# Graph attention on one core: exponent shifted by a bound from the layer norm, head in three stages of tiles, mean of rows on VectorE later, stores behind the last load

### What does this kernel compute?

```python
h = jnp.maximum(_layernorm(x, axis=-1), 0.0)
H = h @ W_fc + b_fc
s_src = H @ w_att[:d]
s_dst = H @ w_att[d:]
scores = s_src[:, None] + s_dst[None, :] + b_att
scores = jnp.where(adj > 0, scores, -1.0e9)
alpha = softmax(scores, axis=1)
return x + alpha @ H
```

### Which lines change?

The shift of the exponent is no longer the largest dot of all rows but a bound on it, -5.7 (|v+|^2 + 1), from the fixed norm of a normalised row, so no weight waits for all rows. The head is done in three stages, tiles 0 to 3, 4 to 15 and 16 to 31, each with its own moments, dots, exponential and split, with masks and statistics put between the steps. `x` is loaded in three transfers, the last one behind the third unit. The vectors of `b_fc` and `w_att` are loaded to one partition and spread by a matmul. The sum of normalised rows moves from TensorE's head to VectorE in the first eight units of group 1. The stores of blocks 0 to 6 move from ScalarE's queue to SyncE's, behind the last load; products and results of a group stand at other units.

```diff
-MAX_SPREAD = 40.0
+MAX_SPREAD = 60.0
 
...
 def _(sp):
-    for k in range(CHUNKS):
-        tiles = slice(k * PER, (k + 1) * PER)
+    for k in range(2):
+        tiles = slice(*STAGES[k])
         sp.dma_start(x_sb[:, tiles, :], x_v[:, tiles, :]).then_inc(x_landed[k], 16)
...
+        if n == 2:
+            tiles = slice(*STAGES[2])
+            sp.dma_start(x_sb[:, tiles, :], x_v[:, tiles, :]).then_inc(x_landed[2], 16)
+    for k in range(BLOCKS - 1):
+        sp.wait_ge(results_ready, k + 1)
+        rows = slice(k * PER, (k + 1) * PER)
+        sp.dma_start(out_v[:, rows, :], x_sb[:, rows, :]).then_inc(out_stored, 16)
+    for m in range(1, PER, 2):
+        row = (BLOCKS - 1) * PER + m
+        sp.wait_ge(last_results_ready, m + 1)
+        sp.dma_start(out_v[:, row, :], x_sb[:, row, :]).then_inc(out_stored, 16)
...
+    pool.wait_ge(a_cols_landed, 16)
+    nc.gpsimd.tensor_copy(a_wide[:], a_cols[:].unsqueeze(2).to_broadcast([P, 2, P])).then_inc(a_wide_ready, 1)
...
+    for k, (t0, t1) in enumerate(STAGES):
+        tiles = slice(t0, t1)
+        pool.wait_ge(w_ready, k + 1)
+        nc.gpsimd.tensor_copy(w_cols[:, tiles, 0], w_j[:, tiles]).then_inc(pool_chain, 1)
...
+        nc.gpsimd.tensor_tensor(w_cols[:, tiles, 2], w_rest[:, tiles], w_cols[:, tiles, 1], ALU.subtract).then_inc(w_cols_ready, 1)
...
+    act.dma_start(line[:, 0:D], b_fc.unsqueeze(0)).then_inc(line_landed, 16)
+    act.dma_start(line[:, D:3 * D], w_att.unsqueeze(0)).then_inc(line_landed, 16)
+    act.dma_start(line[:, 3 * D:3 * D + 1], b_att.unsqueeze(0)).then_inc(line_landed, 16)
     act.dma_start(w_sb[:], w_fc).then_inc(w_landed, 16)
-    act.dma_start(b_row[:], b_fc.partition_broadcast(P)).then_inc(b_landed, 16)
-    act.dma_start(a_row[:].rearrange("p c d -> p (c d)"), w_att.partition_broadcast(P)).then_inc(att_landed, 16)
-    act.dma_start(b_att_col[:], b_att.partition_broadcast(P)).then_inc(att_landed, 16)
-
-    for t in range(T):
-        if t % (2 * PER) == 0:
...
+    for k, (t0, t1) in enumerate(STAGES):
+        act.wait_ge(means_ready, k + 1)
+        for t in range(t0, t1):
+            nc.scalar.activation(relu[:, t, :], x_sb[:, t, :], ACT.Relu, bias=neg_mean[:, t:t + 1]).then_inc(relu_ready, 1)
+        if k == 0:
+            act.wait_ge(v_in_psum, 1)
+            nc.scalar.copy(v_rows[:].rearrange("p c d -> p (c d)"), ps_v).then_inc(v_rows_ready, 1)
+        act.wait_ge(d_ready, k + 1)
+        nc.scalar.activation(w_j[:, t0:t1], d_raw[:, t0:t1], ACT.Exp, bias=minus_bound[:]).then_inc(w_ready, 1)
+        act.wait_ge(w_over_std_ready, k + 1)
+        first, after = split_of(t0), split_of(t1 - 1) + 1
+        for u in range(first, after):
+            weigh(u)
+            if u > first:
+                take_high(u - 1)
+        take_high(after - 1)
+        if k == 0:
+            act.wait_ge(lines_in_psum, 1)
+            nc.scalar.copy(lines[:], ps_lines).then_inc(lines_ready, 1)
 
...
-        if g > 0:
-            for k in range(b0 - GROUPS[g - 1][1], b0):
-                act.wait_ge(results_ready, k + 1)
-                rows = slice(k * PER, (k + 1) * PER)
-                act.dma_start(out_v[:, rows, :], x_sb[:, rows, :]).then_inc(out_stored, 16)
...
+    for m in range(0, PER, 2):
...
+    def moments(k, last_stats):
+
+        tiles = slice(*STAGES[k])
+        link(last_stats)
+        link(nc.vector.tensor_tensor(neg_mean[:, tiles], stats[:, tiles, 4], stats[:, tiles, 1], ALU.add))
...
+        link(nc.vector.tensor_scalar(neg_mean[:, tiles], neg_mean[:, tiles], -0.5, None, ALU.mult))
+        dve.sem_inc(means_ready, 1)
+        link(nc.vector.tensor_tensor(var[:, tiles], var[:, tiles], mean_diff[:, tiles], ALU.add))
...
+        for i in range(9):
+            if i % 3 == 0:
...
+                step = nc.vector.scalar_tensor_tensor(out=rstd[:, tiles], in0=newton[:, tiles], scalar=1.5, in1=rstd[:, tiles],
+                                                      op0=ALU.add, op1=ALU.mult)
+            chain[0] += 1
+            step.then_inc(vector_chain, 1)
+            if k == 0 and i < 6:
+                stats_of(STAGES[1][0] + i)
+            elif k == 0 and i == 6:
+                dve.wait_ge(v_rows_ready, 1)
+                nc.vector.scalar_tensor_tensor(out=product[:], in0=v_rows[:, 1, :], scalar=0.0, in1=v_rows[:, 1, :],
+                                               op0=ALU.max, op1=ALU.mult, accum_out=dst_square[:])
+            elif k == 0:
+                dot_of(i - 7)
+            elif k == 1 and i < 8:
+                mask_quarter(2 + i // 4, i % 4)
+            elif k == 2 and i < 8:
+                mask_quarter(9 + i // 4, i % 4)
+            dve.wait_ge(vector_chain, chain[0])
+
+    def scores(k, last_dot):
+        tiles = slice(*STAGES[k])
+        link(last_dot)
+        nc.vector.tensor_tensor(d_raw[:, tiles], d_dot[:, tiles], rstd[:, tiles], ALU.mult).then_inc(d_ready, 1)
+
+    def row_weights(k):
+        tiles = slice(*STAGES[k])
+        dve.wait_ge(w_ready, k + 1)
+        nc.vector.tensor_tensor(w_over_std[:, tiles], w_j[:, tiles], rstd[:, tiles], ALU.mult).then_inc(w_over_std_ready, 1)
 
...
-        dve.wait_ge(x_landed[k], 16)
-        for t in range(k * PER, (k + 1) * PER):
-            last = nc.vector.bn_stats(stats[:, t, :], x_sb[:, t, :])
-        if k % 2 == 1:
...
-    dve.wait_ge(v_in_psum, 1)
...
-    for t in range(T):
-        dve.wait_ge(relu_ready, t + 1)
-        last = nc.vector.scalar_tensor_tensor(out=low[:, t, :], in0=relu[:, t, :], scalar=1.0, in1=v_rows[:, 1, :],
...
-    nc.vector.reduce_max(d_max[:], d_raw[:], AX_X).then_inc(d_max_ready, 1)
-    mask_quarter(0)
-    dve.wait_ge(d_max_row_ready, 1)
-    nc.vector.reduce_max(d_top[:], ps_d_max, AX_X).then_inc(d_top_ready, 1)
-    mask_quarter(1)
...
+    dve.wait_ge(x_landed[0], 16)
+    for t in range(0, 4):
+        last = stats_of(t)
+    moments(0, last)
+    nc.vector.tensor_scalar(minus_bound[:], dst_square[:], -HALF_NORM, -HALF_NORM, ALU.mult, ALU.add)
+    for t in range(2, 4):
+        last = dot_of(t)
+    scores(0, last)
+    mask_quarter(0, 0)
+    row_weights(0)
+    for i in range(1, 4):
+        mask_quarter(0, i)
     split(0)
     split(1)
     mask_unit(1)
+    for t in range(10, 16):
+        last = stats_of(t)
     split(2)
-    mask_unit(2)
+    moments(1, last)
+    for t in range(4, 16):
+        last = dot_of(t)
+    scores(1, last)
+    mask_unit(4)
+    row_weights(1)
     split(3)
-    mask_unit(3)
-
-    for n in range(MASKS, LAST):
+    mask_unit(5)
+    split(4)
+    mask_unit(6)
+    split(5)
+    for n in range(7, 9):
+        mask_unit(n)
+        for t in range(16 + 8 * (n - 7), 24 + 8 * (n - 7)):
+            last = stats_of(t)
+    moments(2, last)
+    for n in range(11, 15):
+        mask_unit(n)
+        for t in range(16 + 4 * (n - 11), 20 + 4 * (n - 11)):
+            last = dot_of(t)
+    scores(2, last)
+    mask_unit(15)
+    row_weights(2)
+    for u in range(6, 10):
+        split(u)
+        mask_unit(10 + u)
+
+    for n in range(20, LAST):
         g = UNITS[n][0]
         local = n - FIRST[g]
         mask_unit(n)
-        if n < len(SPLITS):
-            split(n)
...
-            dve.wait_ge(mean_in_psum, 1)
-            nc.vector.tensor_scalar(mean_wide[:], ps_mean.to_broadcast([P, P]), 1.0 / N, None,
...
+        if n in range(23, 23 + CHUNKS):
+            rows = x_sb[:, (n - 23) * PER:(n - 22) * PER, :]
+            link(nc.vector.tensor_tensor(rows, rows, b_row.unsqueeze(1).to_broadcast([P, PER, D]), ALU.add))
         if g == 1:
-            if local == 4:
+            if local < CHUNKS:
+                for i in range(PER):
+                    t = local * PER + i
+                    if local == 0:
+                        last = nc.vector.tensor_scalar(row_sum[:, i, :], relu[:, t, :], rstd[:, t:t + 1], None, ALU.mult)
+                    else:
+                        last = nc.vector.scalar_tensor_tensor(out=row_sum[:, i, :], in0=relu[:, t, :], scalar=rstd[:, t:t + 1],
+                                                              in1=row_sum[:, i, :], op0=ALU.mult, op1=ALU.add)
+                link(last)
+            if local == CHUNKS:
                 inverse_of(0)
-            if local in (6, 8, 10, 12):
-                result_of(0, (local - 6) // 2, results_ready)
+                nc.vector.memset(ones_over_n, 1.0 / N)
+                link(nc.vector.tensor_tensor(row_sum[:, 0:2, :], row_sum[:, 0:2, :], row_sum[:, 2:4, :], ALU.add))
+                nc.vector.tensor_tensor(row_sum[:, 0, :], row_sum[:, 0, :], row_sum[:, 1, :], ALU.add).then_inc(row_sum_ready, 1)
+            if local == 12:
+                dve.wait_ge(mean_in_psum, 1)
+                nc.vector.tensor_copy(mean_wide[:], ps_mean).then_inc(mean_wide_ready, 1)
+            if local == 14:
+                dve.wait_ge(mean_H_in_psum, 1)
+                link(nc.vector.tensor_copy(mean_H[:], ps_mean_H))
+            if local in (16, 18, 20, 22):
```

(172 more changed lines are left out.)

67 lines of the change are left out of this document (26 added, 41 removed).

### Where does the old version spend its time?

The page is one execution under the profiler, slowest core; times in us unless marked ns, Lnnn a source line. Parts: engine busy times, 40 slices in busy tenths (PEclk is TensorE's granted clock), DMA queues, the critical chain, the costliest instruction groups (busy, mean ns, idle before and its releaser), DMA issues.

```text
span 200.9 us, 2561 instructions
## 1 busy us (share of the span) xinstructions
PE 172.9 (86%) x929; PEld 124.0 (62%) x929; DVE 133.7 (67%) x326; ACT 31.7 (16%) x86; POOL 3.4 (2%) x19
## 2 busy tenths in 40 slices
PE   0200998799999999999999999999999999999950
PEld 0100997567667677676676776676576665778730
DVE  1778952989968887865454669886364555559751
ACT  2666000958610000000004000000000002100010
POOL 2000000200000000000000000000000000000000
PEclk9999999999999999999999999999999999999996
DMA  6899999999999999999999999999999999911111
GB/s 176 194 403 421 429 422 421 321 344 429 424 424 424 416 421 422 419 421 417 420 416 418 414 415 417 422 419 418 420 415 418 422 422 422 398 60 52 73 35 54
DMA packets 14414, 71.82 MB, mean 357 GB/s; under 512 B 1856, under 2 KB 2880, under 8 KB 9408
## 3 DMA queue, kind: packets, MB, share of 16 engines
q1 hardware_dynamic: 11952, 69.21, 84.7%
q10 hardware_dynamic: 2448, 2.43, 3.9%
HBM read 69.54 MB, written 2.10 MB: 357 GB/s over the span
## 4 chain that ended last, share of the span: by engine, by line
PE 85%; DVE 5%; DMA 4%; SPq 1%; ACT 1%; issue 1%; DVEq 0%
PE bank L623 33%; PE bank L629 30%; PE bank L645 10%; PE bank L599 7%; DMA x_sb<-x 4%; PE bank L669 4%; PE bank L659 1%; DVE stats L429 1%; SPq L230 1%; DVE x_sb L411 1%; DVE x_sb L419 0%; ACT weighted L312 0%; DVE rstd L453 0%; DVE newton L452 0%; DVE newton L451 0%
## 5 line engine op out<-in xcount | busy, mean ns | idle before, releaser
L374 DVE TENSOR_SCALAR mask<-ring 128x2048 fp32r<-128x2048 int32 (+1 forms) x70 | 75.5, 1102 | 43.5 <-PE bank L645 43.2
L623 PE MATMUL bank<-mask,high 128*128 128x512 f32 x256 | 79.2, 411 | 2.0 <-ACT high L317 2.0
L629 PE MATMUL bank<-mask,low 128*128 128x512 f32 x256 | 74.9, 394 | 0.0
L623 PEld LDWEIGHTS bank<-mask,high 128*128 128x128 f32 x256 | 46.2, 190 | 22.0 <-issue 10.7
L629 PEld LDWEIGHTS bank<-mask,low 128*128 128x128 f32 x256 | 48.6, 190 | 10.9
L330 ACT COPY sums_T<-bank 128x512 f32<-128x512 f32 x8 | 4.2, 597 | 130.5 <-PE bank L629 130.5
L599 PE MATMUL bank<-rstd,relu 128*128 128x1 f32 x64 | 13.8, 352 | 11.3 <-DVEq L455 11.3
L645 PE MATMUL bank<-mask,w_cols 128*32 128x512 bf16 x256 | 22.9, 394 | 0.0
L599 PEld LDWEIGHTS bank<-rstd,relu 128*128 128x128 f32 x64 | 13.7, 333 | 11.6 <-DVEq L455 11.6
L645 PEld LDWEIGHTS bank<-mask,w_cols 128*32 128x32 bf16 x256 | 4.3, 95 | 12.7 <-issue 12.7
L429 DVE BATCH_NORM_STATS2 stats<-x_sb 128x6 f32<-128x128 f32 x32 | 6.7, 279 | 6.9 <-DMA x_sb<-x 6.8
(11 more groups left out here) (75 smaller groups left out, 39.1 us busy)
## 6 DMA issues: line engine op xcount, KB each, us to landing
ring<-adj SPq DMA_DIRECT2D x39, 1024.0 KB, 12.2
ring<-adj SPq DMA_DIRECT2D x32, 768.0 KB, 10.2
x_sb<-x SPq DMA_DIRECT2D x8, 256.0 KB, 6.5
out<-x_sb ACTq DMA_DIRECT2D x7, 256.0 KB, 6.6
ring<-adj SPq DMA_DIRECT2D x4, 256.0 KB, 15.0
out<-x_sb ACTq DMA_DIRECT2D x4, 64.0 KB, 1.8
a_row<-w_att ACTq DMA_DIRECT2D x1, 128.0 KB, 7.6
w_T<-w_fc_t ACTq DMA_DIRECT2D x1, 64.0 KB, 3.9
```

The source lines that it names most:

```text
L374: nc.vector.tensor_scalar(mask[:, n % MASKS, 0:cols], ring[:, n % RING, 0:cols], 0.0, None, ALU.is_gt).then_inc(masks_ready, 1)
L623: nc.tensor.matmul(bank[:, b, :], high[:, t, :], mask[:, n % MASKS, cols], start=(t == 0), stop=False)
L629: last = nc.tensor.matmul(bank[:, b, :], low[:, t, :], mask[:, n % MASKS, cols], start=False, stop=(t == T - 1))
```

### What were the times without the change?

| | |
|---|---|
| median of 3 runs | 203.44 us (203.05 to 203.72) |
| the profiled execution: its time, its span | 202.71 us, 200.9 us |
| TensorE matmul busy | 172.9 us (86%) |
| VectorE busy | 133.7 us (67%) |
| ScalarE busy | 31.7 us (16%) |
| loading queue (x and adj) | 69.21 MB |
| masks of 128x1536 and 128x2048, each | 957 and 1225 ns |
| granted TensorE clock | full for all but the last stretch |

### What was predicted before the run?

The loads were taken to bind after the shorter head: last sums at 177 us, near 180 with 2 to 3 us of mask waits, then a 9.9 us tail, span about 189.5 and 2 us more: 191.5 us, range 187 to 197.

### Did it help?

| | before | changed |
|---|---|---|
| median of 4 runs | 203.25 us | 189.01 us |
| profiled execution: time, span | 202.71, 200.9 us | 189.04, 187.3 us |
| first sum of TensorE starts | 36.62 us | 12.48 us |
| TensorE matmul, VectorE busy | 172.9, 133.7 us | 164.5, 144.4 us |

The forecast was 191.5 us, range 187 to 197.

What follows compares the result with a forecast made beforehand.

Steps and rivals of the forecast that it cites:

- The start moves by about 22 us: TensorE's first sums, after four tiles instead of the whole head: start near 14 us instead of 36.62, about 22 us earlier.
- It does not come back whole, because the loads then bind: Loading queue after the shortened head: 69.21 MB at 411 to 419 GB/s, 165 us or so, ending at 168 to 171 us.
- Started at 14 us, TensorE's sums would end at 168 us, but for the loads: TensorE's sums over three stretches: 154.4 us of work, so a start at 14 us would end at 168 us.
- starving in the head: Slower side: interleaved VectorE work starves TensorE through the first group, stopping loads; about 205 us, chance of slower 0.02.
- Masks of the second group cost 2 to 3 us: Second group: 32 multiply-adds of about 0.34 us join VectorE's 0.96 us masks; TensorE's waits there add 2 to 3 us.
- The last load 4 us earlier, at 168 to 171 us, and the last sums 7 us behind it: End of loading: some 4 us earlier, at 168 to 171 us; VectorE's remaining masks and results put last sums at 177.

### Why the time came as predicted, and which steps of the sum did not

**The main cause.** The kernel is 14.2 us faster because TensorE's sums over the mask begin at 12.48 us instead of 36.62, once the shift of the exponent no longer needs all rows and the head's first stage has four tiles. What became of these 24.1 us can be read from the start of the denominators behind each pair of units: the lead is 22.5 us at the first pair, 15.5 at units 4 and 5, 14.8 at the end of group 0 and 13.2 at the last pair, and the tail is 0.4 us shorter. So 1.6 us went in the first pair (slow matmuls, and 0.86 us for the weights' columns from GpSimd), 7.0 in the second stage, 0.7 in the rest of group 0 and 1.6 in groups 1 and 2. That leaves 13.6 us, the difference of the two spans; the medians are 14.2 apart.

**"The start moves by about 22 us."** Right in kind and nearly in size: forecast 14 us, measured 12.48. The mean's matmuls are a part of this: the kernel before with one tile in that sum instead of 32 started its sums 5.0 us earlier and took 198.57 us, 4.8 less (3.6 between the traced executions). The remaining 9.4 us of the 14.2 are what all the rest added to that; the bound and the three stages were not run apart from each other.

**"It does not come back whole, because the loads then bind."** The mechanism was there, and in group 0 it takes back what is gained ahead of it. With the second stage's dots left out, units 4 and 5 ended 2.8 us earlier and the time was 189.1 us, the same; with TensorE's 4.5 us gap filled by matmuls, they ended 2.4 us earlier and the time was 189.25 us, the same. In both, and in the changed kernel, group 0 ends between 93.96 and 94.12 us. Without the dots the pairs from units 18 and 19 on come every 4.98 us on average, which is two loads of 1 MiB at 421 GB/s, where TensorE needs 4.43 us. The Trainium skill, "DMA: Bandwidth & Descriptors", section "Where 436 GB/s comes from", gives 435 GB/s as the ceiling of the on-chip memory's ports and 425 as measured for one load of 16 MB; the 417 to 422 GB/s of this trace agree with that. The same section has the DRAM side bind such loads at about 358 GB/s, which it works out as a stack's 716 GB/s over two cores; here only one core runs, the loads are not held to that, and the measurement decides.

**"Started at 14 us, TensorE's sums would end at 168 us, but for the loads."** This step failed, by 7 us. I took the 154.4 us of TensorE's gapless stream of before as its need after, and put the rest of the loss on the loads. With eight of the 72 loads left out, so that masks waited for TensorE and not for data, the denominators of the last pair still came at 175.19 us, and the kernel took 187.0 us. Loads and masks therefore took some 2 us, not the 11 to 12 of the forecast (9 for loads, 2 to 3 for masks); the rest had been lost before 36 us, where TensorE waited 4.5 us for the second stage and ran its next matmuls at half pace. I had named starving in the head only as the way to the slower side, and gave it nothing in the sum.

**The clock.** In the changed kernel TensorE is idle from 24.6 to 29.0 us, and the granted clock reads:

```profile
24.60:29.00 4.40, 0.00 (x0) 0.00 (x0) 3.02 (x6) 3.35 (x11) 1.53 (x4) 0.84 1.00 419
29.00:34.00 5.00, 4.95 (x12) 3.92 (x13) 4.93 (x8) 2.22 (x6) 0.00 (x0) 0.50 1.01 419
34.00:36.60 2.60, 2.60 (x17) 1.50 (x16) 1.97 (x9) 0.00 (x0) 0.00 (x0) 0.92 1.02 425
```

0.50 is the level of 1.2 GHz. The same four matmuls took 2.04 us there and 1.17 with the gap filled. The Trainium skill, "TensorE: Matmul & The Clock Gate", section "What's actually happening", says that TensorE's clock is gated to half by default and released by recent activity; the rows after the idle stretch agree. The sixteen matmuls of units 4 and 5 took 6.32 us in this trace and 3.84 with the gap filled. In two other traces with the same wait (eight loads left out; stores put back between the loads) they took 5.42, so the clock's cost there is 1.6 to 2.5 us, and none of it shows in the time.

The slow matmuls at the very start show the same pace, though the windows print 1.00 for them. The trace's list of clock changes has no entry ahead of 17.34 us, and none ahead of 39.95 us in the kernel before; where there is none, the views print 1.00. That first entry is "full", and the pace goes from 0.43 to 0.23 us a matmul within one matmul of it, in the traces of all eight kernels. By this pace the clock was at half from 12.48 to 17.34 us, and from 36.62 to 39.95 us before:

```profile
36.62 2.04 PE L623 MATMUL bank<-mask,high 128*128 128x512 f32 x4 [1.95 <-ACT high L317]
...
40.08 1.08 PE L623 MATMUL bank<-mask,high 128*128 128x512 f32 x4
```

So a full clock is on record for the kernel before only from 39.95 us on. The 1.00 printed ahead of that is no sign that the mean's matmuls (19.66 to 33.5 us) ran at full clock, and behind them and a wait of 1.95 us the sums still began at half pace.

**"Masks of the second group cost 2 to 3 us."** Right in kind, over-sized. The multiply-adds took 346 ns each as forecast, and a mask with four of them takes VectorE 2.05 us for a unit, where TensorE takes 1.77. TensorE waited 0.62 us for such a mask at 112.12 us, and from unit 36 to unit 41 it fell 1.1 us further behind the kernel with eight loads left out, which has the same row sum but had its masks made earlier. So the row sum cost some 1.1 us where the loads had used up VectorE's lead, as far as the two traces tell; no run leaves it out by itself.

**"The last load 4 us earlier, at 168 to 171 us, and the last sums 7 us behind it."** The last load is issued at 152.0 us and lands 20.6 us later, at 172.6; before it was issued at 163.1 and landed 15.3 us later, at 178.4. So it came 5.8 us earlier, and 1.6 us behind the range. (The forecast's own "168 to 171" and "4 us earlier" do not fit together: the second gives 174.) TensorE's last denominators start at 177.86 us, 5.3 us behind the last load, but not because of VectorE: from 112 us to the end of the sums the chain is TensorE without a gap. Keeping the stores behind the loads did matter: put back between them, the kernel took 190.63 us, 1.6 more, and TensorE then waited for masks at 157.7 and 160.2 us.

**How the total came near.** The forecast had the sums end near 180 us, where the kernel before had 191; by the same mark (the start of the last denominators, 191.06 us before) they end at 177.9, and the tail is 0.4 us shorter. It gave 11 to 12 us to loads and masks, where the lead shrank by 2.3 us in all from unit 6 on, and nothing to the units before, where it shrank by 8.6 (1.6 and 7.0). The two errors nearly cancel, and the sums began 1.5 us earlier than forecast, so the agreement is largely luck.

**What holds the changed kernel** is several limits close together: VectorE's third stage (units 8 and 9 end at 43.6 to 44.4 us in every staged kernel with the dots; the 44.4 of the changed kernel is 0.8 above that limit), the loads at the end of group 0, the row sum on VectorE up to 112 us, and TensorE from there on. Fewer loads together with the filled gap gave 186.72 us, only 0.3 less than fewer loads alone, since TensorE again waited 1.64 us for the mask of unit 9.

### What carries over to other kernels?

When a head is shortened, write down for each later stretch what every stream alone could do (here TensorE 4.43 us and loads 4.98 us a pair), and take the gaps inside the new head into the sum: the stream of the kernel before was gapless only because it started late. An edit that gains 2.5 us at one point and nothing in the time is no evidence that its cause is wrong; compare the same marker (here the denominators of a pair) in both traces and see where the lead is handed back. Matmuls that look like a load in the head may cost less than their busy time: 13.8 us of them were worth 4.8 at most.

### What did the runs show of the hardware that was not expected?

With 3.62 us of useless fp32 matmuls in a wait of 4.5 us the granted clock stayed at 1.00 instead of 0.50, and the next sixteen matmuls took 3.84 us instead of 6.32 (5.42 in two other traces with the unfilled wait). Half pace at the start of the sums (2.04 us for four matmuls) also stands in every trace where the views print a clock of 1.00, since no clock change is recorded yet: there the pace of the matmuls tells the clock, and the printed 1.00 does not.
